# Last weight blocks of a fused attention and feed-forward kernel taken token tile by token tile

**Profile.** The page is one execution under the profiler, slowest core; times in us unless marked ns, Lnnn a source line. Parts: engine busy times, 40 slices in busy tenths (PEclk is TensorE's granted clock), DMA queues, the critical chain, the costliest instruction groups (busy, mean ns, idle before and its releaser), DMA issues.

```text
span 3764.8 us, 58345 instructions; the slowest of 8 cores (3751.1 to 3764.8 us)
## 1 busy us (share of the span) xinstructions
PE 3405.0 (90%) x20396; PEld 1765.9 (47%) x20396; DVE 2582.2 (69%) x5610; ACT 1266.2 (34%) x1618; POOL 20.9 (1%) x40
## 2 busy tenths in 40 slices
PE   6999988888887787689899999999999999999992
PEld 3766654554444444344444444444444444444441
DVE  1444478998888788644576666667677777766665
ACT  1111159999898788622200000000001111100002
POOL 0000000000000000000000000000000000000000
PEclk9999989999999999899999999999999999999996
DMA  9532210111111732355411111132222222211104
GB/s 166 104 66 58 47 30 16 25 25 22 27 25 33 105 56 51 64 182 190 154 43 40 40 37 40 38 84 82 62 82 94 83 95 82 73 51 34 62 29 156
DMA packets 147837, 258.78 MB, mean 69 GB/s; under 512 B 68576, under 2 KB 78816, under 8 KB 137696
## 3 DMA queue, kind: packets, MB, share of 16 engines
q1 hardware_dynamic: 139680, 217.29, 20.3%
q0 software_dynamic: 7872, 37.75, 6.5%
HBM read 229.70 MB, written 63.05 MB: 78 GB/s over the span
## 4 chain that ended last, share of the span: by engine, by line
PE 77%; issue 7%; ACT 7%; DVE 5%; DMA 4%; SPq 0%; DVEq 0%; ACTq 0%; POOL 0%; POOLq 0%
PE ps L462 32%; PE ps L477 16%; PE ps L427 6%; PE ps L330 6%; PE ps L383 4%; PE ps L361 3%; ACT PTs L528 3%; ACT Pbig L507 3%; PE ps L325 3%; PE ps L321 3%; PE ps L398 3%; DMA rd<-rr 2%; DVE Sbig L684 1%; DVE Ost L657 1%; DMA Rsb<-rd 1%
## 5 line engine op out<-in xcount | busy, mean ns | idle before, releaser
L462 PE MATMUL ps<-x2T,dec 128*128 128x512 bf16 x5632 | 1218.1, 379 | 12.4 <-DVE dec L760 9.6
L462 PEld LDWEIGHTS ps<-x2T,dec 128*128 128x128 bf16 x5632 | 551.4, 98 | 678.4 <-issue 15.8
L477 PE MATMUL ps<-dec,hT 128*128 128x512 bf16 x2816 | 611.3, 379 | 8.6 <-DVE hT L839 3.2
L684 DVE TENSOR_SCALAR_CACHE_REDUCE Sbig<-ps 128x1024 f32<-128x1024 f32 (+3 forms) x464 | 504.4, 1107 | 68.4 <-PE ps L361 56.4
L361 PE MATMUL ps<-K,Qt 128*128 128x512 bf16 (+2 forms) x1264 | 387.3, 372 | 108.2 <-DVE Ssml L684 59.1
L507 ACT ACTIVATE Pbig<-Sbig,mneg 128x2048 bf16<-128x2048 f32 (+7 forms) x256 | 428.4, 1673 | 59.6 <-DVE mneg L703 58.6
L477 PEld LDWEIGHTS ps<-dec,hT 128*128 128x128 bf16 x2816 | 274.9, 98 | 345.1 <-issue 18.2
L590 ACT ACTIVATE sil<-ps 128x512 f32<-128x512 f32 x176 | 95.7, 594 | 967.2 <-PE ps L462 960.1
L528 ACT ACTIVATE PTs<-ps 128x1024 bf16<-128x1024 bf16 (+1 forms) x378 | 363.1, 972 | 13.8 <-PE ps L383 12.1
L748 DVE TENSOR_SCALAR dec<-X 128x512 uint16<-128x512 uint16 x792 | 183.4, 288 | 250.1 <-PE ps L477 160.3
L398 PE MATMUL ps<-PTs,V 128*128 128x512 bf16 x1148 | 353.5, 386 | 0.8 <-DVE Ost L657 0.8
(11 more groups left out here) (82 smaller groups left out, 2462.0 us busy)
## 6 DMA issues: line engine op xcount, KB each, us to landing
X<-units_in SPq DMA_DIRECT2D x264, 256.0 KB, 2.6
Rsb<-rd SPq DMA_DIRECT2D x64, 256.0 KB, 5.0
xres<-xres_in SPq DMA_DIRECT2D x16, 1024.0 KB, 9.6
x2d<-r SPq DMA_DIRECT2D x16, 1024.0 KB, 4.9
xs<-x_in POOLq DMA_DIRECT2D x7, 2048.0 KB, 19.8
wq<-wq_in POOLq DMA_DIRECT2D x4, 2048.0 KB, 84.2
qd<-Qst SPq DMA_DIRECT2D x64, 128.0 KB, 2.0
Qt<-qd SPq DMA_DIRECT2D x16, 512.0 KB, 7.2
```

Source lines behind the costliest of these rows:

```text
L462: ins = te.matmul(bank(4 * (m % 2) + 2 * up + half), wt[:, n, 128 * b:128 * b + 128], x2T[:, 4 * n + b, 512 * half:512 * half + 512], star ...
L477: ins = te.matmul(bank(tt), hT[:, 11 * n + b, 128 * tt:128 * tt + 128], wt[:, n, :], start=(b == 0 and n == 0), stop=(b == 10 and n == 3))
L684: v.tensor_scalar(S_row(s)[:, 1024 * e:1024 * e + wid], sbuf2(n)[:, :wid], -SCALE, None, ALU.mult, ALU.min, accum_out=mm[:, s % 4, e:e + 1 ...
```

**Timings so far.**

| what | value |
|---|---|
| time, median of 3 runs (lowest to highest) | 3763.41 us (3760.18 to 4081.94) |
| profiled execution, its own time | 3766.6 us |
| its span on the slowest core (all cores) | 3764.8 us (3751.1 to 3764.8) |
| TensorE (PE) busy | 3405.0 us, 90% |
| VectorE (DVE) busy | 2582.2 us, 69% |
| ScalarE (ACT) busy | 1266.2 us, 34% |
| PE in the last of 40 slices | 2 tenths |
| HBM traffic | 229.70 MB read, 63.05 MB written |

**Reference program.**

```python
x = L0_attn_x                                   # [4, 4096, 2048] f32
x = _layernorm(x + _L0_attn_ref(x, Wq, Wk, Wv, Wo))
x = _layernorm(x + _L0_ffn_ref(x, ...))         # the change acts here

def _L0_ffn_ref(x, gate_up_packed, gate_up_scales, down_packed, down_scales):
    w_gu = _dequant_fp4(gate_up_packed, gate_up_scales, 128)   # [2*5632, 2048]
    w_down = _dequant_fp4(down_packed, down_scales, 128)       # [2048, 5632]
    gate, up = split(x @ w_gu.T)
    y = (silu(gate) * up) @ w_down.T
    return y / sqrt(mean(y * y, -1) + 1e-6)

def _layernorm(x, eps=1e-5):
    return (x - mean(x)) / sqrt(var(x) + eps)
```

**Change tried.** The last five of the 264 blocks (t = 259 to 263, blocks 6 to 10 of the last column group of the second pass) leave the loop over blocks. TensorE takes them in an outer loop over the eight token tiles: 20 matmuls in a row for each tile, after which that tile's bank is complete. ScalarE now evicts all eight banks of this group, tile by tile. The sum of squares of y in the second pass, so far from VectorE's statistics instructions, comes from ScalarE as four Square activations per tile with an accumulated sum; three column groups of it are taken earlier, as they complete. The scale of y is worked out for each tile by itself (three small VectorE instructions and one root on ScalarE) and not once for all eight; ScalarE normalises tile j - 2 after the root of tile j. Four residual loads (x2f 2 to 5) go out after block 258, two more (in other SBUF places than before) after the last dequantisation. The first pass keeps its order. (Some lines of context around the hunks are left out.)

```diff
@@ -109,6 +109,8 @@
 NSEQ = 264
 
+LAST = 259
+
 
@@ -181,11 +183,12 @@
     yres = [sb(f"yres{b}", 8 * b if b < 4 else 64 + 8 * (b - 4), [128, D], F32)
             for b in range(8)]
-    x2f = [sb(f"x2f{b}", 48 + 8 * b if b < 2 else 116 + 8 * (b - 2), [128, D], F32)
-           for b in range(8)]
+    X2F_KB = (48, 56, 116, 138, 160, 182, 32, 40)
+    x2f = [sb(f"x2f{b}", X2F_KB[b], [128, D], F32) for b in range(8)]
 
     yb = sb("yb", 204, [128, 8, 4, 6], F32)
     zb = sb("zb", 204.75, [128, 2, 4, 6], F32)
+    junk = sb("junk", 205, [128, 512], BF16)
     ident = sb("ident", 206, [128, 128], BF16)
@@ -210,6 +213,8 @@
     zr = sb("zr", 207.53125, [128, 2], F32)
     zbi = sb("zbi", 207.5625, [128, 2], F32)
+    yq = sb("yq", 207.59375, [128, 8, 4], F32)
+    ya = sb("ya", 207.71875, [128, 8], F32)
 
@@ -250,6 +255,7 @@
     dXf = [sem(f"dXf{b}") for b in range(8)]
     dOut = [sem("dOutA"), sem("dOutB")]
+    tL, aYq, vYa = sem("tL"), sem("aYq"), sem("vYa")
     tU, vB, vOr, vDec, vH, vY = (sem("tU"), sem("vB"), sem("vOr"), sem("vDec"), sem("vH"),
@@ -273,6 +279,12 @@
 
     EPI = {140 + 9 * j: j for j in range(8)}
+
+    def y_count(p, dg, tt):
+
+        if p == 1 and dg == 3:
+            return 28 + tt + 1
+        return 4 * (4 * p + dg) + tt // 2 + 1
 
@@ -433,7 +445,7 @@
 
 
-            for t in range(NSEQ):
+            for t in range(LAST):
                 p, v = divmod(t, 132)
@@ -479,6 +491,16 @@
                                             stop=(b == 10 and n == 3))
                 ins.then_inc(tU, 1)
+            for tt in range(8):
+                for t in range(LAST, NSEQ):
+                    b = t - NSEQ + 11
+                    if tt == 0:
+                        te.wait_ge(vDec, t + 1)
+                    for n in range(4):
+                        ins = te.matmul(bank(tt), hT[:, 11 * n + b, 128 * tt:128 * tt + 128],
+                                        bf(dec[t % 5][:])[:, n, :], start=False,
+                                        stop=(b == 10 and n == 3))
+                ins.then_inc(tL, 1)
 
@@ -559,11 +581,21 @@
                 x2T_evac(k)
 
-            def y_rstd(p):
-                sc.wait_ge(vYi, p + 1)
-                if p == 1:
-                    sc.wait_ge(vZ, 8)
-                sc.activation(yr[:], yi[:], AF.Sqrt).then_inc(aYr, 1)
+            def y_squares(tt, dg):
+                sc.wait_ge(vY if tt % 2 and dg < 3 else aY, y_count(1, dg, tt))
+                q = 8 * dg + tt
+                if q >= 1:
+                    sc.wait_ge(aYq, q)
+                sc.activation(junk[:], yres[tt][:, 512 * dg:512 * dg + 512], AF.Square,
+                              accum_out=yq[:, tt, dg:dg + 1]).then_inc(aYq, 1)
+
+            def y_rstd(j):
+                if j is None:
+                    sc.wait_ge(vYi, 1)
+                    sc.activation(yr[:], yi[:], AF.Sqrt).then_inc(aYr, 1)
+                else:
+                    sc.wait_ge(vYi, j + 2)
+                    sc.activation(yr[:, j:j + 1], yi[:, j:j + 1], AF.Sqrt).then_inc(aYr, 1)
 
@@ -589,7 +621,7 @@
                         sc.activation(sil[half][:], bank(4 * (gm % 2) + half), AF.Silu,
                                       scale=UP14).then_inc(aSl, 1)
-                elif v >= 88 and (v - 88) % 11 == 10:
+                elif v >= 88 and (v - 88) % 11 == 10 and t < LAST:
                     dg = (v - 88) // 11
@@ -604,13 +636,22 @@
                                 sc.wait_ge(dOut[1], 64)
                         sc.activation(dst, bank(tt), AF.Copy, scale=UP14).then_inc(aY, 1)
+                    if p == 1:
+                        for tt in range(8):
+                            y_squares(tt, dg)
                 if t == 134:
-                    y_rstd(0)
+                    y_rstd(None)
                 if t in EPI:
                     normalise(0, EPI[t])
-            y_rstd(1)
-            for j in range(8):
-                normalise(1, j)
+            for j in range(10):
+                if j < 8:
+                    sc.wait_ge(tL, j + 1)
+                    sc.activation(yres[j][:, 1536:2048], bank(j), AF.Copy,
+                                  scale=UP14).then_inc(aY, 1)
+                    y_squares(j, 3)
+                    y_rstd(j)
+                if j >= 2:
+                    normalise(1, j - 2)
 
@@ -761,27 +802,33 @@
                                 ALU.mult).then_inc(vDec, 1)
 
-            def y_stats(p, dg):
+            def y_stats(dg):
                 for tt in range(8):
-                    q = 4 * (4 * p + dg) + tt // 2 + 1
-                    v.wait_ge(vY if tt % 2 else aY, q)
-                    src = (yst[tt][:] if p == 0
-                           else yres[tt][:, 512 * dg:512 * dg + 512])
-                    v.bn_stats(yb[:, tt, dg, :], src).then_inc(vYb, 1)
-
-            def y_scale(p):
-                v.wait_ge(vYb, 32 * p + 32)
+                    v.wait_ge(vY if tt % 2 else aY, y_count(0, dg, tt))
+                    v.bn_stats(yb[:, tt, dg, :], yst[tt][:]).then_inc(vYb, 1)
+
+            def y_scale():
+                v.wait_ge(vYb, 32)
                 for j in range(8):
                     ins = v.bn_aggr(ymv[:, j, :], yb[:, j, :, :])
                 ins.then_inc(vYm, 1)
-                v.wait_ge(vYm, p + 1)
+                v.wait_ge(vYm, 1)
                 v.tensor_tensor(ysq[:], ymv[:, :, 0], ymv[:, :, 0], ALU.mult).then_inc(vYq, 1)
-                v.wait_ge(vYq, p + 1)
+                v.wait_ge(vYq, 1)
                 v.tensor_tensor(yms[:], ysq[:], ymv[:, :, 1], ALU.add).then_inc(vYs, 1)
-                v.wait_ge(vYs, p + 1)
+                v.wait_ge(vYs, 1)
                 v.tensor_scalar(ye[:], yms[:], 1e-6, None, ALU.add).then_inc(vYe, 1)
-                v.wait_ge(vYe, p + 1)
+                v.wait_ge(vYe, 1)
                 v.reciprocal(yi[:], ye[:]).then_inc(vYi, 1)
+
+            def y_scale_last(j):
+                v.wait_ge(aYq, 25 + j)
+                v.tensor_reduce(ya[:, j:j + 1], yq[:, j, :], AX.X, ALU.add).then_inc(vYa, 1)
+                v.wait_ge(vYa, j + 1)
+                v.tensor_scalar(ye[:, j:j + 1], ya[:, j:j + 1], 1.0 / D, 1e-6, ALU.mult,
+                                ALU.add).then_inc(vYe, 1)
+                v.wait_ge(vYe, j + 2)
+                v.reciprocal(yi[:, j:j + 1], ye[:, j:j + 1]).then_inc(vYi, 1)
 
@@ -793,7 +840,7 @@
                     v.wait_ge(dXf[j], 16)
                     x2 = x2f[j]
-                v.wait_ge(aYr, p + 1)
+                v.wait_ge(aYr, 1 if p == 0 else j + 2)
                 v.scalar_tensor_tensor(z[:], z[:], yr[:, j:j + 1], x2[:], ALU.mult,
@@ -840,7 +887,7 @@
                                 bank(4 * (m % 2) + 2 + half), UP14, sil[half][:],
                                 ALU.mult, ALU.mult).then_inc(vH, 1)
-                    elif w >= 88 and (w - 88) % 11 == 10:
+                    elif w >= 88 and (w - 88) % 11 == 10 and e < LAST:
                         dg = (w - 88) // 11
@@ -858,19 +905,21 @@
                 if 0 <= e < NSEQ:
                     p, w = divmod(e, 132)
-                    if w >= 88 and (w - 88) % 11 == 10:
-                        y_stats(p, (w - 88) // 11)
+                    if p == 0 and w >= 88 and (w - 88) % 11 == 10:
+                        y_stats((w - 88) // 11)
                 if t == 138:
-                    y_scale(0)
+                    y_scale()
                 if t in EPI:
                     residual(0, EPI[t])
                 if t - 1 in EPI:
                     z_stats(0, EPI[t - 1])
                 if t - 2 in EPI:
                     z_scale(0, EPI[t - 2])
-            y_scale(1)
+            y_scale_last(0)
             for j in range(8):
                 residual(1, j)
+                if j < 7:
+                    y_scale_last(j + 1)
                 z_stats(1, j)
@@ -1036,8 +1085,10 @@
                         sy.wait_ge(vYb, 32)
                         sy.dma_start(out=x2f[j][:], in_=x2d[8 + j]).then_inc(dXf[j], 16)
-            sy.wait_ge(tU, NSEQ)
+            sy.wait_ge(tU, LAST)
             for j in range(2, 8):
+                if j == 6:
+                    sy.wait_ge(vDec, NSEQ)
                 sy.dma_start(out=x2f[j][:], in_=x2d[8 + j]).then_inc(dXf[j], 16)
```

**Estimate beforehand.** TensorE was taken to bound the down projection, VectorE's serial walk over eight tiles its end. First residual at 3673, plus 55.0 us old path to the end, plus 3.5 us small steps, gave 3731.5; predicted 3731 us, between 3723 and 3741.

**After the run.** Change in run time: -0.89%.

The changed kernel takes 3728.8 us (median of five runs, 3728.2 to 3733.6) where the kernel before took 3763.4; the ratio of the times is 0.9911, with a 95% interval of 0.9893 to 0.9929, so about 0.9% faster.

A forecast was written before the change was run, and what follows sets the result against it.

The forecast's parts named there:

- the first residual: On VectorE after tile 0's matmuls, eviction, square, small steps, table load and root: at 3673 us instead of 3709.78.
- The mechanism and the path to the end: Last 160 matmuls reordered, none removed: tile 0 completes first, so VectorE's serial walk over eight tiles starts earlier.
- the start of the last stage: End of block 258, when idle VectorE starts the dequantisation that waited for it: at about 3663.9 us.
- the sum: Whole kernel: 3673 + 55 + 3.5 = 3731.5 us, some 33 us less of the span and of the measured 3763.4.
- What bounds the end: Down projection's end: TensorE stops about 66 us before the span ends; VectorE's serial walk, 5.97 us per tile, sets it.
- When the walk can start: Tile 0's matmuls: about 1 us wait for the last weight block, end near 3669.2, first residual at 3673 us.
- The price of small steps per tile: VectorE's walk: the per-tile small steps come seven times more, estimated 0.5 us each, 3.5 us in all.
- ScalarE and TensorE keep pace: Last stage, per tile: ScalarE's own work about 4.5 us and TensorE's 4.3 both stay under VectorE's 6.5 us.
- The feared other side: ScalarE's Square and Sqrt needing different tables: two loads per tile, 2.6 us, ending near 3770; slower by over 2%: 0.02.
- The chance of 0.97: Whole kernel's time: probability given to a result within 2%, beside 0.01 for faster and 0.02 for slower by over 2%.

**Why the prediction was right, and which of its terms were off.**

The main cause of the gain is that VectorE's walk over the eight token tiles, which sets the end, now starts 26 us before TensorE's last matmul and no longer 11.4 us after it. Measured from the end of the last block that is still taken over all tiles, the first residual moved from 45.9 to 9.6 us, 36.3 us earlier; the walk from there to the end grew from 55.0 to 58.5 us; the stretch fell from 100.9 to 68.1 us, by 32.8 us. With TensorE's order put back alone, and the rest of the change kept, the stretch was 95.4 us and the time 0.9984 of the kernel before.

The mechanism and the path to the end were forecast as they came. What failed is in the sizes. The term that was furthest off is the start of the last stage: the forecast took it over from the profiled execution of the kernel before, 3663.9 us, and so put everything ahead of it at no change; in the changed kernel it came at 3661.34, 2.6 us earlier. The first residual was put 0.5 us too early after that moment. The two together are the miss of the sum: 3731.5 us of span forecast, 3729.4 measured.

- **What bounds the end.** The prediction said that TensorE stops about 66 us before the end and that VectorE's serial walk then sets it. Right. With half of the last layer-norm statistics left out the step from tile to tile fell from 6.38 to 5.14 us and the whole stretch by 10.4 us. Matmuls were not removed: about 34.5 us of TensorE's work lie in the stretch in either kernel, and after the change VectorE works underneath them.
- **When the walk can start.** The prediction saw that the last weight block cannot be decoded before the block five places ahead is done, so that TensorE would wait about 1 us inside tile 0. Right: one wait of 1.17 us. The first residual was put 9.1 us after the reordered part begins; it came at 9.6 us. Of the 0.5 us, about half lies ahead of the end of tile 0's matmuls, the rest in the chain from there to the residual, 4.0 us where 3.8 was forecast (an eviction, a square, three small steps, the table load, a root).
- **The price of small steps per tile.** Three small VectorE instructions for each tile, by the forecast's estimate 0.5 us, seven times in the walk: 3.5 us. The walk did grow by 58.5 - 55.0 = 3.5 us, but that the two agree so well is in part luck: the step grew from 5.97 to 6.38 us, 0.41 us and not 0.5, so 2.9 us in seven steps. The rest comes mainly from two single waits that the forecast did not have, 0.46 us in one step and 0.55 us behind the last tile's statistics where 0.17 is usual. What causes them stays open.
- **ScalarE and TensorE keep pace.** Forecast 4.5 and 4.3 us per tile under VectorE's 6.5. ScalarE had 4.2 us of work and, once the walk ran evenly, waited 2.16 us in each step for VectorE.
- **The feared other side,** two table loads per tile if Square and Sqrt needed different tables, did not come: one load of 1.28 us stands in the whole stretch, ahead of the first root. The Trainium skill's page "ScalarE: Activation LUTs" (section "What ACT_TABLE_LOAD costs") gives about 1283 ns for the load, as here, and about 1380 ns more for a drain; this trace shows no drain of that length, as the load starts 0.08 us after the reciprocal that released it (3669.21 to 3669.29) and the root follows 0.02 us after its end.
- **The sum.** Forecast 33 us less, 3731 us; measured 3728.8 us, inside the range of 3723 to 3741. The chance of 0.97 for "within 2%" says less than the sum: it covers a small gain and none alike, and read by itself it forecasts no gain. The sum did forecast one, and the measured 0.7 to 1.1% is clear of none.

Two further readings follow. First, taking only three blocks by tiles delayed the first residual by 10.7 us and the end by 10.9 us: the gain is the lead of the walk, block by block. Second, both halves are needed. With the tile order but the scale held back until all eight tiles were there, the stretch was 98.3 us; with the per-tile normalisation but the old order 95.4; with both 68.1.

The statistics of y moved to ScalarE gave TensorE nothing in the rest of the second pass. In the trace of either kernel TensorE waits 2.6 us there for evictions; the time that VectorE saved became waiting for TensorE's blocks (69.7 us where it was 57.7, in the 240 us from 3360). About 1.8 us of the 34.6 between the two medians (33.5 by the ratio) lie ahead of the last stage. In the profiled executions it is 2.6 us, and the first pass, which is the same in both kernels, is already 2.57 us apart (an eviction at 2622.96 and 2620.39 us). The starts of the last stage differ by up to 30 us between the cores of one execution, and the interval of the ratio (27 to 40 us) holds the 32.8 without this difference. Why executions and cores differ there stays open.

**What to carry to other kernels.**

When one engine works through a serial epilogue after the matmuls end, look for the order of the last matmuls that completes one output tile early: here it cost TensorE nothing but one wait of 1.17 us, and the gain was the lead of the first residual (36.3 us) less what the walk grew by (3.5 us). The order alone is worth little if a reduction over all tiles still stands in front of the epilogue (2.6 us here), so both have to go together. The weight buffers set a price on the lead: the last block is not decoded before a buffer is free, and with five buffers, five blocks by tiles cost the wait of 1.17 us and three cost none. More than five were not tried.

**What the runs showed of the hardware that was not expected.**

- A Square of 512 columns with an accumulated sum is two instructions on ScalarE: 0.63 us, and 0.19 us to read the accumulator, overlapping to 0.73 us in all (3667.71 to 3668.44).
- Copy, Square, Sqrt and Identity alternate on ScalarE through the last stage with one table load of 1.28 us, ahead of the first Sqrt.
- The last stage is alike on the eight cores of the profiled execution of the changed kernel, 68.0 to 68.3 us, while its start is not: the cores reached it between 3631.0 and 3661.3 us.
